# Local attention by token groups, with the masks and part of the weight fit in the first stage

## The chip, the cores and the metric

The kernel runs on the 8 cores of one Trainium2 chip. Each core runs the same program on its own share of the data and no core waits for another. The metric is the device time in microseconds of the slowest core. Three runs before the change took 525.7, 527.7 and 527.95 us; the median is 527.7 us.

## The reference

The input x has shape (4, 2048, 256). With LN a layer norm without gain or bias, the reference computes

```
x = x + local_attention(LN(x)) @ w_proj + b_proj      16 heads of 16, windows: |key - query| <= 32
x = x + (LN(x) @ CB^T) * SCB / 127 + bias
x = x + causal_attention(LN(x) with positions added to q and k) @ Wo
x = x + (LN(x) @ CB^T) * SCB / 127 + bias
```

Two cores share one of the four sequences. Both do the local part of all 2048 tokens; from the causal attention on, each has its own 1024 tokens (every second one).

## The kernel before, in words

Five phases follow each other, with a barrier of all engines between them (`barrier_and_clear`):

- **First stage** (`token_phase`, "first"): 8 groups of 256 tokens: norm, transpose, queries, keys and values. Matmuls are made exact by splitting operands into an upper and a lower part. ScalarE and VectorE cast the products into `parts` and `v_rows`, and the SP queue stores them to DRAM (L505, L509). From group 2 on SP also loads the first pieces of the query and key rows back into the tiles `query_rows` and `key_rows` (L518 waits for the stores, L157 issues), in pieces of 3/8, 2/8 and 3/8 of the tokens.
- **Window stage** (`attention_phase` with `windows`): local attention. The work is 16 groups, each 4 heads (k, 0 to 3) by 512 queries (g, 0 to 3). Before the change the order is k outer, g inner. A list of slots orders all engines: in slot n, TensorE does the score matmuls of group n - LEAD in two halves (L1150 adds the mask, L1156 the products), two pairs of "jobs" of another group, which are the scores once more with the queries as rows for the row maxima (L1218, L1223 masks, L1229 products), the values of the group one slot earlier (L1181), and the transpose of a finished group's maxima ("turn", L1270). Groups with g of 0 or 3 ("edge groups" below) need one mask matmul more per bank. With LEAD 4 and BEHIND 4, the jobs of group x stand in slot x, its turn in slot x + 1, its scores in slot x + 4, its values in slot x + 5.
- VectorE reduces each job's bank (L1390), GpSimd splits the maxima into two halves (L1449 to L1453), TensorE turns them, ScalarE copies them out (L1326), and SP places them as extra query rows by two DMAs (`place_tops`, L1057); the scores of the group wait for those (`tops_in`). ScalarE takes the exponentials (L1340) and copies the outputs with their sums out of the bank (L1316).
- Every two groups make a span (x, 0 to 7). SP sends its sums into a 128-row layout (`send_sums`, L232) and its products to `at` (`send_products`, four DMAs, L241). VectorE inverts the sums one slot later (`invert_sums`, L252, INVERT_LAG 1), SP stores the inverses to DRAM (`store_inverse`, L260) and loads them back broadcast over rows (`load_inverse`, L271), and an engine multiplies (`scale_span`, L284): GpSimd for spans 0 to 5 in the window stage, VectorE for 6 and 7 in the middle stage. All these DMAs stand on the SP queue, in its program order, between the loads of rows (L157), of values (`load_v`, L1047) and the placed maxima.
- **Window stage, start**: VectorE takes the largest entries of the causal weights (L170), TensorE turns and shares them (L177, L192), VectorE finds the fit (L183 to L209), ScalarE casts the masks and unit matrices (L1286 to L1291); only then does TensorE do its first job (`mask_set`, L1218). TensorE also transposes CB once (L1250).
- **Middle stage** (`token_phase`, "middle"): projection (L739), residual add (L554), norm, feed-forward (L743), norm, queries, keys and values of the causal layer. Every projection waits for `scaled`.
- **Causal stage** and **last stage**, which the change touches only by the placing of `proj_b` and the way `span` is written.

The job planner gives each group's jobs a due slot from LEAD and BEHIND; for the window stage the result is four jobs per slot.

## Time and profile before

| | us |
|---|---|
| median of three runs | 527.7 |
| profiled execution, slowest core | 527.72 |
| its span, core 2 | 525.9 |
| spans of the eight cores | 514.3 to 525.9 |
| TensorE busy | 430.9 (82%) |
| VectorE busy | 341.2 (65%) |
| ScalarE busy | 284.1 (54%) |
| GpSimd busy | 139.4 (27%) |

The profile is of core 2. Times count from the first instruction. By the timeline the first stage ends with its last TensorE work at 65.8 us, the window stage's last values end at 183.1, the middle stage begins at 190.5, the causal stage at about 277 and the last stage at about 498. "Granted clock" is the share of TensorE's full 2.4 GHz that was granted; 0.50 is 1.2 GHz.

### The profile page before, as it was taken

What the parts mean: (1) busy time and instruction counts of PE and PEld (TensorE: products, weight loads), DVE (VectorE), ACT (ScalarE), POOL (GpSimd) and SP (SyncE); (2) the same over time, 40 slices, a digit from 0 to 9 for tenths busy, and PEclk for the clock granted to TensorE, in tenths of its full rate; (3) what the DMA queues carried; (4) which work ended last, traced back from release to release, by engine and by line L of the source; (5) the groups of instructions that cost most, each with busy time, mean ns of one, the idle gap of its engine ahead of it and who ended that gap; (6) DMA issues with size and microseconds to landing.
All of it is one profiled execution on the core that took longest, in us unless ns stands there. A gap on an engine that the chain in (4) does not pass through costs nothing. (4 is left out here: it accounts for less than half of the span.)

```text
span 525.9 us, 14781 instructions; the slowest of 8 cores (514.3 to 525.9 us)
## 1 busy us (share of the span) xinstructions
PE 430.9 (82%) x5802; PEld 259.6 (49%) x5802; DVE 341.2 (65%) x805; ACT 284.1 (54%) x413; POOL 139.4 (27%) x297
## 2 busy tenths in 40 slices
PE   0659957987978517899988999999999999996766
PEld 0659923555646415799981333323334433432355
DVE  3635445544353015999639889998999899774065
ACT  3436551454355504655640355777776778887523
POOL 1312116331223224754200221023611010000165
PEclk9997965597698859999995569998999999999789
DMA  6687676567633341013565112332001010000012
GB/s 200 169 169 189 185 190 142 119 146 162 130 79 84 69 93 42 2 52 103 137 168 140 53 37 52 94 82 70 4 3 24 24 25 1 24 2 22 13 33 70
DMA packets 57181, 44.76 MB, mean 85 GB/s; under 512 B 14104, under 2 KB 51192, under 8 KB 57112
## 3 DMA queue, kind: packets, MB, share of 16 engines
q1 hardware_dynamic: 57112, 43.82, 34.0%
q8 instruction: 46, 0.75, 0.7%
q14 instruction: 23, 0.19, 0.1%
HBM read 26.95 MB, written 13.11 MB: 76 GB/s over the span
## 5 line engine op out<-in xcount | busy, mean ns | idle before, releaser
L1340 ACT ACTIVATE causal_probs<-causal_s_bank 128x1024 f32<-128x1024 f32 (+3 forms) x160 | 139.0, 895 | 45.0 <-PE causal_s_bank L1119 27.8
L1400 DVE TENSOR_REDUCE causal_part<-causal_m_bank 128x1 f32<-128x512 f32 x192 | 118.8, 683 | 12.0 <-PE causal_m_bank L1238 10.8
L1238 PE MATMUL causal_m_bank<-key_rows,query_rows 48*128 48x512 f16 (+1 forms) x320 | 106.6, 397 | 11.0 <-DVE causal_part L1400 4.7
L1119 PE MATMUL causal_s_bank<-query_rows,key_rows 52*128 52x256 f16 (+3 forms) x640 | 100.1, 267 | 0.9 <-DMA query_rows<-causal_top_rows 0.2
L1187 PE MATMUL causal_o_bank<-causal_probs,causal_V 128*17 128x256 f32 (+3 forms) x1280 | 93.9, 368 | 1.3 <-ACT o_sb L1316 1.1
L1396 DVE CUSTOM_DVE_ANT_0 causal_junk<-causal_m_bank,masks 128x256 bf16<-128x256 f32 (+1 forms) x128 | 63.7, 552 | 8.1 <-PE causal_m_bank L1238 7.7
L1390 DVE TENSOR_REDUCE window_part<-window_m_bank 128x4 f32<-128x512 f32 x64 | 41.0, 683 | 38.4 <-PE window_m_bank L1229 38.4
L1119 PEld LDWEIGHTS causal_s_bank<-query_rows,key_rows 52*128 52x128 f16 x640 | 37.4, 96 | 56.5 <-issue 28.0
L1238 PEld LDWEIGHTS causal_m_bank<-key_rows,query_rows 48*128 48x128 f16 x320 | 27.6, 95 | 45.3 <-DVE causal_part L1400 24.8
L284 POOL TENSOR_TENSOR at<-at,inv 64x1024 f32<-64x1024 f32 (+1 forms) x12 | 21.7, 1805 | 101.1 <-DMA inv<-attn_inv 101.1
L1340 ACT ACTIVATE window_probs<-window_s_bank 128x1024 f32<-128x1024 f32 x32 | 31.8, 1013 | 15.3 <-PE window_s_bank L1156 15.3
L1187 PEld LDWEIGHTS causal_o_bank<-causal_probs,causal_V 128*17 128x17 f32 x1280 | 21.8, 96 | 32.1 <-issue 22.4
L775 PE MATMUL first_qk_bank<-first_xT_q,qkv_a 128*128 128x256 f32 x192 | 29.5, 310 | 9.9 <-DVE first_xT_q L588 9.9
L1449 POOL TENSOR_SCALAR causal_neg<-causal_top 128x8 f32<-128x8 f32 x16 | 3.8, 238 | 125.0 <-DVE causal_top L1408 124.4
L1218 PE MATMUL window_m_bank<-window_mask_m,window_eyes 64*128 64x512 bf16 x64 | 24.3, 494 | 12.2 <-DVE window_part L1390 9.8
L775 PEld LDWEIGHTS first_qk_bank<-first_xT_q,qkv_a 128*128 128x128 f32 x192 | 27.2, 215 | 10.5 <-DVE first_xT_q L588 10.5
L1123 PE MATMUL causal_s_bank<-ident_b,causal_mask_k 64*128 64x64 bf16 x256 | 31.1, 198 | 0.0
L1326 ACT ACTIVATE window_top_rows<-window_m_bank 8x512 f16<-8x512 f32 x16 | 9.4, 587 | 39.7 <-PE window_m_bank L1270 39.6
L605 DVE SCALAR_TENSOR_TENSOR first_parts<-first_qk_bank,fit,first_parts 128x512 f16<-128x512 f32 x16 | 12.0, 751 | 25.8 <-ACT first_parts L665 25.8
L739 PE MATMUL middle_y_bank<-proj_a,at 128*128 128x256 f32 x64 | 16.9, 414 | 12.5 <-DVE at L284 12.2
L1181 PE MATMUL window_o_bank<-window_probs,window_V 128*17 128x64 f32 x1024 | 22.8, 251 | 2.8 <-issue 1.5
L252 DVE RECIPROCAL sums<-sums 128x32 f32<-128x32 f32 (+1 forms) x16 | 4.8, 299 | 29.9 <-DMA sums<-o_sb 29.9
(160 smaller groups left out, 727.0 us busy)
## 6 DMA issues: line engine op xcount, KB each, us to landing
window_V<-values SPq DMA_DIRECT2D x16, 272.0 KB, 4.0
values<-first_v_rows SPq DMA_DIRECT2D x8, 272.0 KB, 3.3
values<-middle_v_rows SPq DMA_DIRECT2D x8, 272.0 KB, 3.0
causal_V<-values SPq DMA_DIRECT2D x8, 272.0 KB, 4.7
X<-in_x SPq DMA_DIRECT2D x8, 256.0 KB, 8.7
q_parts<-first_parts SPq DMA_DIRECT2D x8, 256.0 KB, 3.3
k_parts<-first_parts SPq DMA_DIRECT2D x8, 256.0 KB, 2.8
at<-o_sb SPq DMA_DIRECT2D x32, 64.0 KB, 3.3
```

What stands on the lines that cost most here:

```text
L284: engine.tensor_tensor(at, at, w["inv"][base:base + HG * D, x % 2, 0:cols.stop - cols.start], ALU.mult).then_inc(w["scaled"], 1)
L775: last = pe.matmul(bank, w[w_qkv][:, w_half, c, i * P:(i + 1) * P], x[:, g % 2, x_half, c, :], start=(p == 0 and not middle), stop=(p == l ...
L1119: last = pe.matmul(bank[:, off:GW], KA[rows, at, PAD + kb * P:PAD + (kb + 1) * P], QA[rows, at, PAD + g * GW + off:PAD + (g + 1) * GW], st ...
L1123: last = pe.matmul(bank[:, off:off + KSTEP], mask_k[all_rows, :], w["ident_b"][all_rows, all_rows], start=False, stop=True)
L1181: last = pe.matmul(o_bank[32 * i:32 * i + VW, n * WQ:(n + 1) * WQ], V[:, g * (GW // WQ) + n, k * HG + i, :], probs[:, n_pv % PROBS, j, n * ...
L1187: last = pe.matmul(o_bank[32 * i:32 * i + VW, off:GW], V[:, kb, k * HG + i, :], probs[:, n_pv % PROBS, j, off:GW], start=first, stop=(u == ...
L1218: pe.matmul(bank[:], eyes[rows, 0:P // WQ].rearrange("p n q -> p (n q)"), mask_m[rows, 1].unsqueeze(1).broadcast_to([SIDE, TG, P]), start= ...
L1238: last = pe.matmul(bank_of("job", i + a)[:, h * n:(h + 1) * n], QA[rows, at + h, PAD + t * P:PAD + (t + 1) * P], KA[rows, at + h, PAD + c ...
L1340: act.activation(probs[:, u % PROBS, HE * half:HE * (half + 1), off:GW], s_bank[:, n_half % 2, :, off:GW], ACT.Exp, scale=exp_scale).then_ ...
L1390: ins = dve.tensor_reduce(part[:, j, t:t + TG, 0], bank[:].rearrange("p (a k) -> p a k", k=P), AX, ALU.max)
L1396: ins = dve.tensor_tensor_reduce(junk[:, n_job % 2, h * n:(h + 1) * n], bank[:, h * n:(h + 1) * n], mask_q[:, BANK - n:BANK], 1.0, LOWEST, ...
L1400: ins = dve.tensor_reduce(part[:, j, t, c:c + 1], bank[:, 0:n], AX, ALU.max)
```

## The change

The order of the window groups becomes g outer, k inner, so that a span is half of all heads of 512 tokens. Row loads then bring all heads of a piece at once (`load_block`, 16 DMAs for a piece, in the first stage for the first two pieces). The masks are cast on GpSimd and the largest weights are taken on VectorE at the end of the first stage. LEAD and BEHIND go from 4 to 3, INVERT_LAG from 1 to 3. The projections of the middle stage wait only for the spans of their own tokens, and the load of span 6's inverses moves to the head of the middle stage. The weights `proj_a` and `proj_b` are loaded in a new row order (four DMAs for two).

```diff
-LATE = 7
+LATE = 9
+BLOCK_LOADS = 2 * ROW_LOADS
+def load_block(queue, w, parts, piece, i, arrived):
+    upper, i = divmod(i, ROW_LOADS)
+    side, i = divmod(i, ROW_LOADS // SIDES)
...
+    queue.dma_start(dst[row:row + n * D, upper * pairs:(upper + 1) * pairs, PAD + first:PAD + last],
+                    src[:, side::SIDES, first:last]).then_inc(arrived, 16)
...
 def span(w, x):
+    if x < WINDOW_SPANS:
+        g, half = divmod(x, 2)
+        rows, chunks = slice(half * HG * D, (half + 1) * HG * D), slice(0, KC)
+        cols, inverse = slice(g * BANK, (g + 1) * BANK), w["inverse"][0][x]
...
+def set_window_masks(pool, w):
+    mask_q, mask_f = mask_views(w, True)
+    pool.wait_ge(w["masks_in"], 16 * 2)
+    for to, x in ((w["mask_k"], mask_f), (w["mask_m"], mask_q)):
+        pool.tensor_copy(to[:].rearrange("p a k -> p (a k)"), x).then_inc(w["window_masks"], 1)
+    for side in range(SIDES):
+        rows = slice(side * SIDE, (side + 1) * SIDE)
+        pool.wait_ge(w["window_masks"], 2 + side)
+        pool.tensor_copy(w["eyes"][rows], w["ident"][rows, rows].unsqueeze(1).broadcast_to([SIDE, BANK // WQ, WQ])
+                         ).then_inc(w["window_masks"], 1)
...
+                if middle:
+                    load_inverse(sp, w, spans_done - 2)
                 if joined:
                     send_sums(sp, w, spans_done - 1)
                     send_products(sp, w, spans_done - 1)
...
-                            for i in range(n * ROW_LOADS // of, (n + 1) * ROW_LOADS // of):
-                                load_row(sp, w, scr["qk"], 0, PIECES[piece], i, scr["first_in"][piece])
+                            loads = BLOCK_LOADS if first_phase else ROW_LOADS
+                            for i in range(n * loads // of, (n + 1) * loads // of):
+                                if first_phase:
+                                    load_block(sp, w, scr["qk"], PIECES[piece], i, scr["first_in"][piece])
...
-                if middle:
-                    scale_span(dve, w, spans_done - 2)
                 if joined:
                     invert_sums(dve, w, spans_done - 1)
...
-                        if middle and stage == "project" and g == NGR // 2 - 1:
-                            scale_span(dve, w, spans_done - 1)
+                        if middle and stage == "project" and g in (NGR // 2 - 1, NGR // 2):
+                            scale_span(dve, w, spans_done - 2 + (g == NGR // 2))
...
+                        if first_phase and g == NGR - 1:
+                            dve.wait_ge(w["late_in"], 16 * LATE)
+                            largest_of(dve, w, late_weights(w)[0], 1)
...
+                        if first_phase and g == NGR - 1:
+                            set_window_masks(pool, w)
...
-                            pe.wait_ge(w["scaled"], spans_done - 1 + (g >= NGR // 2))
+                            pe.wait_ge(w["scaled"], g // 2 * 2 + 2 if middle else spans_done - 1 + (g >= NGR // 2))
...
-    groups = [(k, g) for k in range(STEPS) for g in (range(QG) if windows else CAUSAL_ORDER[k])]
+    groups = ([(k, g) for g in range(QG) for k in range(STEPS)] if windows else
+              [(k, g) for k in range(STEPS) for g in CAUSAL_ORDER[k]])
...
-    LEAD, BEHIND, TURN = (4, 4, 1) if windows else (7, 6, 2)
+    LEAD, BEHIND, TURN = (3, 3, 1) if windows else (7, 6, 2)
...
-    INVERT_LAG = 1 if windows else 4
+    INVERT_LAG = 3 if windows else 4
...
+                later = ([(0, 0, i) for i in range(BLOCK_LOADS)] if windows else
+                         [(k, half, i) for k in range(1, STEPS) for half in range(2) for i in range(ROW_LOADS)])
...
-                load_rows(sp, w, scr["qk"], 0, PIECES[-1], scr["first_in"][-1])
+                if not windows:
+                    load_rows(sp, w, scr["qk"], 0, PIECES[-1], scr["first_in"][-1])
                 load_v(0)
...
-                    if 0 < n + 1 < QG + 0:
+                    if windows and n % QG == QG - 1 and n // QG + 1 < QG:
+                        load_v(n // QG + 1)
...
-                            if i > 1:
+                            if i > 1 and not windows:
                                 load_inverse(sp, w, x - 1)
                             send_products(sp, w, x)
-                        elif i % 2 == 0 and i:
+                        elif i % 2 == 0 and i and not windows:
                             store_inverse(sp, w, x - 1)
...
+                    if windows:
+                        for x in inverted_in(n - INVERT_LAG):
+                            store_inverse(sp, w, x)
+                        for x in inverted_in(n - INVERT_LAG - 1):
+                            load_inverse(sp, w, x)
...
-                if windows:
-                    turn_largest(pe, w, fit_bank, 1)
-                    share_largest(pe, w, fit_bank, 1)
...
                         if windows and x == HG - SIDES:
+                            turn_largest(pe, w, fit_bank, 1)
+                        if windows and x == 2 * HG - SIDES:
+                            share_largest(pe, w, fit_bank, 1)
                             turn_cb()
...
+                    for n in inverted_in(slot - INVERT_LAG):
+                        invert_sums(dve, w, SPAN0 + n)
+                    if windows and slot == 0:
+                        keep_largest(dve, w, fit_bank, 1)
+                    if windows and slot == 1:
+                        find_fit(dve, w, fit_bank, 1, C ** -0.5)
...
-                todo += [(copied_at(min(2 * x + 3, GROUPS - 1)) + 2, 1, x) for x in range(GROUPS // 2 - 2)]
+                todo += [(copied_at(min(2 * x + 3, GROUPS - 1)) + (INVERT_LAG + 1 if windows else 2), 1, x)
+                         for x in range(GROUPS // 2 - 2)]
```

## Rows read from the trace of the kernel before

**Rows 1.** Waits, 67 to 195 us: engine, line, what ended it; total, times, longest.
```profile
DVE sums L252 <- DMA sums<-o_sb: 26.6, 6, 7.5
```
**Rows 2.** Windows: stretch, each engine's busy us, granted clock, DMA share, GB/s.
```profile
40.00:66.00 26.00, 25.77 (x196) 25.57 (x196) 13.46 (x27) 15.45 (x27) 3.96 (x12) 0.90 0.71 191
69.00:103.00 34.00, 27.65 (x361) 13.97 (x365) 17.47 (x34) 11.43 (x16) 13.75 (x23) 0.50 0.64 138
103.00:184.00 81.00, 63.96 (x1961) 43.75 (x1952) 28.25 (x48) 41.64 (x56) 23.06 (x41) 0.85 0.52 112
```
**Rows 3.** Timeline, first slots of the window stage: start, duration, engine, line.
```profile
67.87 0.91 ACT L1281 ACTIVATE at<-at,scb 128x256 f32<-128x256 f32 x2 [1.46 <-PEq L141]
...
71.05 0.58 PE L1218 MATMUL window_m_bank<-window_mask_m,window_eyes 64*128 64x512 bf16 x1
...
73.87 0.61 PE L1218 MATMUL window_m_bank<-window_mask_m,window_eyes 64*128 64x512 bf16 x1 [0.79 <-DVE window_part L1390]
...
91.63 0.61 PE L1150 MATMUL window_s_bank<-window_eyes,window_mask_k 64*128 64x64 bf16 x4
...
103.88 0.39 PE L1150 MATMUL window_s_bank<-window_eyes,window_mask_k 64*128 64x512 bf16 x2
```
**Rows 4.** Timeline, slots at the full clock, by their turns and scores.
```profile
147.87 0.39 PE L1270 MATMUL window_m_bank<-ident_h,window_top_parts 128*8 128x128 f16 x4
...
152.18 0.38 PE L1270 MATMUL window_m_bank<-ident_h,window_top_parts 128*8 128x128 f16 x4 [0.16 <-POOL window_top_parts L1453]
...
166.34 0.39 PE L1150 MATMUL window_s_bank<-window_eyes,window_mask_k 64*128 64x64 bf16 x4
...
169.24 0.39 PE L1150 MATMUL window_s_bank<-window_eyes,window_mask_k 64*128 64x512 bf16 x2
```
**Rows 5.** Lines, TensorE, 103 to 184 us: busy, mean ns, idle before, releasers.
```profile
L1218 PE MATMUL window_m_bank<-window_mask_m,window_eyes 64*128 64x512 bf16 x40 | 13.5, 434 | 6.8 <-DVE window_part L1390 4.6 <-issue 2.3
```
**Rows 6.** Timeline, TensorE's idle time before an instruction that nothing shown released.
```profile
177.85 0.39 PE L1150 MATMUL window_s_bank<-window_eyes,window_mask_k 64*128 64x64 bf16 x4 [2.59 <-issue]
```
**Rows 7.** Timeline, one span's sums and one group's maxima through the SP queue.
```profile
125.59 0.58 SPq L232 DMA_DIRECT2D sums<-o_sb  x1
...
126.17 0.59 ACT L1326 ACTIVATE window_top_rows<-window_m_bank 8x512 f16<-8x512 f32 x1 [1.17 <-PE window_m_bank L1270]
...
129.99 0.35 DVE L252 RECIPROCAL sums<-sums 128x32 f32<-128x32 f32 x1 [3.74 <-DMA sums<-o_sb]
...
131.03 1.46 SPq L1057 DMA_DIRECT2D query_rows<-window_top_rows  x2
```
**Rows 8.** Chain that ended last, in order of time: start, duration, what.
```profile
501.82 1.97 DMA attn_inv<-sums
...
503.81 3.86 DMA inv<-attn_inv
```
**Rows 9.** Timeline, end of the window stage.
```profile
175.65 0.60 ACT L1316 ACTIVATE o_sb<-window_o_bank 128x512 f32<-128x512 f32 x1
...
177.14 0.60 SPq L232 DMA_DIRECT2D sums<-o_sb  x1
...
180.53 0.55 SPq L271 DMA_DIRECT2D inv<-attn_inv  x1
...
187.25 2.33 POOL L284 TENSOR_TENSOR at<-at,inv 64x1024 f32<-64x1024 f32 x1 [5.23 <-DMA inv<-attn_inv]
```
**Rows 10.** Timeline, start of the middle stage.
```profile
190.49 0.56 SPq L232 DMA_DIRECT2D sums<-o_sb  x1
...
195.26 5.45 PE L739 MATMUL middle_y_bank<-proj_a,at 128*128 128x256 f32 x16 [12.17 <-DVE at L284]
...
199.03 0.69 DVE L554 TENSOR_TENSOR X<-middle_y_bank,X 128x512 f32<-128x512 f32 x1 [2.29 <-PE middle_y_bank L739]
```
**Rows 11.** Timeline, SP queue, first stage.
```profile
30.30 6.04 SPq L505 DMA_DIRECT2D k_parts<-first_parts  x1
```
**Rows 12.** The row loads by their line: duration ns min/median/max, first and last start.
```profile
L157 SPq DMA_DIRECT2D key_rows<-k_parts x72: 309/427/2084, 44.4 to 360.1; - x72
```

133 lines of the change are left out of this document (69 added, 64 removed).

## The prediction

> **What bounds the kernel now.** I read the spans of the cores, then the page's busy shares and 40 slices, then the timeline at every barrier, and only then the stages that the change touches. TensorE has most to do over the whole span, so a gain has to appear as less idle TensorE time, a higher granted clock, or a shorter gap at a barrier. The chain of waits covers only the last 27 us and says nothing of this change; I use it for two undisturbed DMA times [rows 8].
>
> In the window stage (67.9 to 190.5 us) the reader is to see four things. (1) TensorE's first job starts at 71.05, 3.2 us after ScalarE was through the barrier at 67.87, since masks and fit come first; the first scores come at 91.63 [rows 3]. (2) From 69 to 103 the clock is 0.50, 1.2 GHz, although TensorE is busy 27.65 of 34 us; TensorE had been idle or waiting between job pairs before and in the first slots. From 103 to 184 it is 0.85 on average, which is 24 us more at the low level, and TensorE is busy 64 of 81 us [rows 2]. (3) VectorE stands 26.6 us in six waits for the DMA that brings the sums [rows 1], but TensorE waited for VectorE's reductions only 4.6 us between 103 and 184 [rows 5]. The larger number is idle time of an engine that had slack. (4) The last values end at 183.1, yet the middle stage starts at 190.49: GpSimd multiplies its last span from 187.25 on, because the inverses came through SP late [rows 9, 10]. Then TensorE waits for spans 6 and 7 until 195.26, and the first residual add is at 199.03, 8.5 us after the start [rows 10].
>
> **The sum.** It is made against the profiled execution, 527.72 us (span 525.9 and 1.8 around it), which agrees with the median of 527.7, so a difference carries over unchanged.
>
> *First stage, +1.0 us (bounds 0 and +8).* SP issues 16 more row loads beside the 16 it had, 8 more in each of the two pieces. At the median of 427 ns [rows 12] that is 6.8 us of SP in four groups of about 5 us each, and two more weight loads of about 0.5 us. The stores of queries, keys and values stand behind them, and ScalarE needs those landed two groups later. The data: a piece brings all 16 heads instead of 4. Reckoned from the tiles (96 rows of queries and keys, 8 pairs of heads, 2048 tokens, 2 bytes) all rows are 6.3 MB, 3/8 and 2/8 of it 3.9 MB; before it was a quarter. So 2.9 MB come to 40 to 66 us, where the DMA engines are busy 0.71 at 191 GB/s [rows 2]: full speed there is 269 GB/s, the new data take 11 us of it, and only 7.5 us are free. Some 3 us spill behind the barrier, where nothing needs them before slot 4. TensorE is busy 25.8 of these 26 us and the buffers are double, so I take +1. The work added to VectorE (largest weights) and GpSimd (four casts) fits in their idle time: VectorE is busy 13.5 and GpSimd 4.0 of the 26 us [rows 2]. The trace shows no cast of masks on GpSimd; its bounds are nothing and about 4 us, between two of its multiplications of 2.33 us [rows 9], with 10 us of room. If that cover failed, TensorE's first job would wait for it.
>
> *First job, -3.0 us.* With masks ready, TensorE starts about 0.2 us after the barrier, at 68.1 in place of 71.05 [rows 3]. The turn and share of the largest move behind job pairs; VectorE's short steps for them run while TensorE fills the next pair.
>
> *Lead, three slots for four.* All three are now edge groups. An edge pair takes 73.87 - 71.05 = 2.82 us [rows 3], so a slot 5.64 and three 16.9, and 0.3 for what is left of the CB transposes. First scores: 68.1 + 1.0 + 16.9 + 0.3 = 86.3, before 91.63. I keep the low clock here, as the same work ran at 0.50 [rows 2]. Two scored slots took 12.25 us to 103.88, when the clock rose [rows 3]; I take the same, so the fifth slot is done at 98.6.
>
> *The rest of the slots.* Before, from 103.88 to 183.1, 79.2 us for ten slots with jobs and five without. Now one slot more has jobs and one fewer has none: +4.3 (147.87 to 152.18) - 2.9 (166.34 to 169.24) = +1.4 [rows 4]. The reciprocals three slots behind their sums find these landed: -4.6 [rows 5]. Fewer stops should keep the clock up a little longer: -1 (bounds 0 and -6; 24 us at the low level cost about 24 x (1 - 4.3/6.1) = 7). TensorE's waits that nothing shown released are five in this stretch, 9.3 us, of which the last is 2.59 [rows 6]; the instructions are as many as before, so they stay.
>
> Three slots instead of four make a new wait. From the turn to the scores lie one slot and the turn itself, 4.7 us at full speed. The maxima need: turn 0.4, copy 0.6 and a gap of 0.1, the first of two issues 0.7 [rows 7], and the landing of a small DMA, between 2.0 (quiet) and 4.4 (125.59 to 129.99, busy) [rows 7, 8]: 3.8 to 6.2 us. Behind it on SP stand, in every second slot, sums, four products and a load of inverses, some 4.5 us, which make the next maxima about 1.4 us later: at 126.76 they were copied and SP took them at 131.03 [rows 7], when LEAD 4 still hid it. A stop lets SP catch up, so it does not come in each slot. With GpSimd's splits behind a multiplication that waits for inverses (0.16 us before a turn already [rows 4]) I take +4 in all; ends 0 and +13 (1 us in every job slot).
>
> Values end: 98.6 + 79.2 + 1.4 - 4.6 - 1 + 4 = 177.6, 5.5 us earlier than 183.1.
>
> Small landings are the size that decides here. In quiet and busy stretches this case shows 2.0 and 4.4 us [rows 7, 8]. The Trainium skill (DMA: Bandwidth & Descriptors, "Latency and other measured facts") says that a lighter HBM load makes the fixed cost of a DMA smaller, and its "Anatomy of one DMA" puts that cost at about 2.0 us. By that figure the chain of the maxima would be 3.8 us, shorter than the 4.7, and the term +4 nearly nothing: some 518.6 us. The quiet row agrees with it, the busy one does not.
>
> *The barrier behind it.* The inverses of span 5 are now stored three slots behind the sums and loaded one later, so the tail is longer after the last sums. Count from the copy of group 13's output, which ended 6.85 us before the last values (176.25 to 183.1 [rows 9]): now at 170.75. SP is about 1.8 us behind; sums 0.6, products 3.0 and the load of span 4 0.55 follow, so the store of span 5 is issued at +5.95. Its landing takes 2.0 to 4.4, I take 3.0. The inverses' landing takes 3.9 undisturbed [rows 8] to 6.7 (180.53 to 187.25 [rows 9]), I take 4.5. Then the multiplication, 2.33, and 0.9 to the barrier's end: +16.7, so 187.45 (bounds 185.8 and 191.1) in place of 190.49. Of the 5.5 us, 2.4 are given back here, since it is no longer TensorE but SP and GpSimd that end the stage.
>
> *Middle stage, -2.1 us.* The projection of the first tokens waits only for spans 0 and 1 and starts at once. But VectorE, which must add its result, first waits for the sums of span 7: they are issued behind the load of span 6, at +0.6, land at +3.6, then 0.35 for reciprocals and 1.0 for a memset: first add at +5.2 instead of +8.5. TensorE has the first group by +3.8 (199.03 - 195.26, still at the low clock [rows 10]). From the 3.3 us, 1.2 go back: VectorE's multiplication of span 6, half of GpSimd's 2.33, moves from a wait into its full stretch. If the landing is 4.4, 1.4 us less is gained.
>
> Total: -3.05 - 2.1 = -5.15, so 527.72 - 5.15 = 522.6 us. Causal and last stage are as before.
>
> **The rivals.**
> - *The window stage runs clean* (0.20). Half the row data and the values in fewer DMAs leave the DMA engines freer: landings stay near 2 us, no wait for maxima (-4), the clock stays up after 98 (-5 more), and the tail is at its lower bound (-1.6): 512 us. For it: the stretches at 0.50 behind 103 come after stops. Against it: the five waits with no releaser are untouched.
> - *Maxima too late* (0.17). Three slots are too few at the full clock, and TensorE waits in nearly each job slot, +8.5 instead of +4: 527, no change. For it: the 4.3 us for which maxima waited on SP [rows 7]. Against it: SP has less in its queue, since the row loads of three head groups are gone after slot 4.
> - *First stage stalls, slower* (0.15). The 2.9 MB fill the rings and SP's calls get stuck, as one did for 6.04 us [rows 11]. Stores then land late, ScalarE waits for its buffers and TensorE for ScalarE. It decides from the point where a store lands more than two groups (about 9 us) after its issue; with 11 us of data on 7.5 free this is near. Price 8 us and a further 0.5 for lost clock: 531. Against it: the loads are spread over four groups.
> - *The change does not do what it says* (0.05): the reciprocals still wait, or the projection does, because the order on SP puts their DMAs late. Then 4.6 or 2.1 us are missing: 527.
>
> **How the numbers follow.** The forecast has 0.43, its own range 518 to 526. The range for 8 in 10 is 512 to 531, from the first rival to the third. A measurement of this kernel tells about 0.5% (2.6 us) from no change: under 525.1 is faster, over 530.3 slower. Faster: 0.37 of the forecast's 0.43, all 0.20 of the clean case, 0.05 of the others, 0.62. Slower: 0.13 of the stalled first stage, 0.05 of the maxima, 0.18. Same: 0.20.
>
> **What would show it.** In the changed kernel's timeline: the first job within 0.5 us of the barrier; first scores 17 us later; VectorE's reciprocals without a wait; TensorE's waits before the scores' first matmul, about 4 us together; GpSimd's last multiplication ending 5 to 10 us after TensorE's last values; the first projection at the start of the middle stage and the first residual add 5 us into it. It is wrong if the last work of the first stage comes later than 68 us, if the waits before scores are over 9 us, or if the barrier comes more than 11 us after the last values.

## The result: slower by 4.3%, and where the time went

The changed kernel takes 549.1 us (median of 4 runs, 548.0 to 552.6), the kernel before 527.8 us on the same chip: a ratio of 1.043, 95% interval 1.039 to 1.047. The forecast was 522.6 us. The profiled run of the changed kernel has spans of 541 to 547 us, so the loss is in all cores alike. In some executions the cores of one die (0 to 3 or 4 to 7) run at a lower granted clock and take up to 4% longer; the ratios and intervals below leave these out, and the one profile taken in such a run, that of a1, is read by marks that both dies share. The view of the cores, changed kernel:

```profile
core 5: 540.6 us, clock 0.879
core 6: 547.2 us, clock 0.868
...
die 0 (median of its cores): 545.4 us, clock 0.879
die 1 (median of its cores): 544.8 us, clock 0.873
```

A sum over stages finds the loss. Each number below is the mean over the eight cores of the distance between two marks of the traces. A is VectorE's first operation of the window stage (from the start of the span), B TensorE's first job, C the first scores, D the end of the last values, E VectorE's first operation of the middle stage, F the first residual add, G VectorE's first operation of the causal attention, H its first of the last stage.

```
                A    A-B    B-C    C-D    D-E   E-F    F-G    G-H   H-end   span
before       63.9    3.1   20.6   91.0    7.4   9.0   77.1  221.9   26.0   520.0
changed      83.9    0.1   18.2   95.3   11.1   8.3   79.3  222.8   25.6   544.6
difference  +20.0   -3.0   -2.4   +4.3   +3.7  -0.7   +2.2   +0.9   -0.4   +24.6
```

One profile's mean is good to about 2 us: variants below with the same first stage have A from 83.5 to 85.2, and those with the same window stage C to D from 94.3 to 98.1 and D to E from 10.2 to 11.4.

The first stage, to which loads above all were added, costs 20 us. The window stage with its barrier, B to E, loses 5.6 in total, and the early masks give 3.0. Windows of the changed kernel (core 6; stretch, busy us of TensorE, its weight loads, VectorE, ScalarE, GpSimd, then granted clock, DMA share, GB/s):

```profile
40.00:66.00 26.00, 22.57 (x160) 22.34 (x160) 11.07 (x23) 11.15 (x20) 6.08 (x16) 0.86 0.91 175
66.00:86.00 20.00, 4.75 (x38) 4.36 (x36) 3.51 (x5) 4.17 (x7) 0.00 (x0) 0.80 0.74 197
86.00:104.00 18.00, 14.55 (x133) 6.61 (x134) 7.62 (x18) 4.44 (x7) 7.34 (x11) 0.50 0.32 95
104.00:199.00 95.00, 74.25 (x2137) 49.39 (x2139) 37.90 (x63) 46.92 (x62) 27.11 (x53) 0.79 0.46 99
```

Against [rows 2] look at two columns of the first line together. The DMA engines are busier (0.91 for 0.71) and yet move fewer bytes (175 for 191 GB/s). A full queue that delivers less points to a slow kind of transfer rather than to a lack of time to issue. In the second line TensorE works 4.75 us of 20. The waits of ScalarE, 40 to 88 us, of TensorE, 30 to 90, and of SyncE's queue, 20 to 90 (engine, line, what ended it; total, times, longest):

```profile
ACT first_parts L708 <- DMA q_parts<-first_parts: 19.1, 3, 7.4
```
```profile
PE window_m_bank L1279 <- PEq L142: 12.5, 1, 12.5
PE first_qk_bank L818 <- DVE first_xT_q L629: 11.5, 3, 5.1
```
```profile
SPq L554 <- DMA k_parts<-first_parts: 6.5, 2, 5.1
```

ScalarE waits for stored buffers and TensorE behind the other engines, then 12.5 us at the barrier. Two things follow each other here (means over the cores). Up to ScalarE's last work of the stage, at 76.8 us for 62.1 before, 14.7 us are lost to stores that land late. Behind it SyncE is not done: its last issue ends at 82.8 (62.8 before), 1.1 us ahead of A, which is 5.3 us more. Its row loads take 20.7 us to issue, 32 of 0.65, where 16 of 0.48 took 7.7. On core 6 the last loads and the last stores follow each other without a pause:

```profile
79.28 1.24 SPq L158 DMA_DIRECT2D key_rows<-k_parts  x2
...
82.38 0.83 SPq L541 DMA_DIRECT2D q_parts<-first_parts  x1
...
84.23 0.80 SPq L545 DMA_DIRECT2D values<-first_v_rows  x1
```

Three more views of the window stage belong to the points below: the waits of VectorE and of TensorE, and the timeline from 188 to 217 us.

```profile
DVE sums L271 <- DMA sums<-o_sb: 13.1, 2, 9.0
```
```profile
PE window_s_bank L1209 <- DMA query_rows<-window_top_rows: 13.7, 4, 5.8
```
```profile
187.32 0.79 SPq L290 DMA_DIRECT2D inv<-attn_inv  x1
...
188.15 1.34 SPq L1107 DMA_DIRECT2D query_rows<-window_top_rows  x2
...
194.29 0.61 PE L1209 MATMUL window_s_bank<-eyes,mask_k 64*128 64x64 bf16 x4 [5.76 <-DMA query_rows<-window_top_rows]
...
206.23 2.34 POOL L303 TENSOR_TENSOR at<-at,inv 64x1024 f32<-64x1024 f32 x1 [3.54 <-DMA inv<-attn_inv]
...
209.54 0.52 SPq L290 DMA_DIRECT2D inv<-attn_inv  x1
...
210.11 0.55 SPq L252 DMA_DIRECT2D sums<-o_sb  x1
...
215.87 0.35 DVE L271 RECIPROCAL sums<-sums 128x32 f32<-128x32 f32 x1 [6.26 <-DMA sums<-o_sb]
...
217.28 0.63 DVE L592 TENSOR_TENSOR X<-middle_y_bank,X 128x512 f32<-128x512 f32 x1
```

The packet records of the traces for the row loads of the first stage (packets per core x mean time, and what that takes of sixteen engines; the mean of before is over 40 to 68 us, that of the changed kernel over 40 to 86):

```
                       1,536 bytes                1,024 bytes         together
before                384 x 137 ns = 3.3 us       384 x 68 ns = 1.6      4.9 us
changed              1536 x 161 ns = 15.5 us     1536 x 70 ns = 6.7     22.2 us
```

A packet of 512 bytes of the stores beside them takes 30 ns (17 bytes per ns); a packet of 1,536 bytes of the row loads gives 9.5 bytes per ns.

### The profile page after: what moved, and what is told of

The parts are those of the page before. It is cut to its first block and busy times, and to the rows that moved or that the text cites. A ratio compares the mean times of both kernels' runs of the same rounds, so it can differ in the third digit from the quotient of the medians.

```text
span 547.2 us, 14735 instructions; the slowest of 8 cores (540.6 to 547.2 us)
## 1 busy us (share of the span) xinstructions
PE 433.8 (79%) x5802; PEld 261.3 (48%) x5802; DVE 341.6 (62%) x805; ACT 281.6 (51%) x409; POOL 141.8 (26%) x301
## 5 line engine op out<-in xcount | busy, mean ns | idle before, releaser
L1448 DVE TENSOR_REDUCE causal_part<-causal_m_bank 128x1 f32<-128x512 f32 x192 | 119.1, 683 | 13.2 <-PE causal_m_bank L1299 11.6
L1178 PE MATMUL causal_s_bank<-query_rows,key_rows 52*128 52x256 f16 (+3 forms) x640 | 101.5, 269 | 0.9 <-DMA query_rows<-causal_top_rows 0.4
L818 PE MATMUL first_qk_bank<-first_xT_q,qkv_a 128*128 128x256 f32 x192 | 31.5, 323 | 15.7 <-DVE first_xT_q L629 15.7
L1279 PE MATMUL window_m_bank<-mask_m,eyes 64*128 64x512 bf16 x64 | 24.1, 487 | 18.5 <-PEq L142 12.5
L1248 PEld LDWEIGHTS causal_o_bank<-causal_probs,causal_V 128*17 128x17 f32 x1280 | 21.8, 96 | 32.3 <-issue 22.6
L818 PEld LDWEIGHTS first_qk_bank<-first_xT_q,qkv_a 128*128 128x128 f32 x192 | 28.9, 227 | 16.7 <-DVE first_xT_q L629 16.7
L708 ACT ACTIVATE first_parts<-first_qk_bank,fit 128x512 f16<-128x512 f32 x16 | 10.9, 684 | 32.6 <-DMA q_parts<-first_parts 26.1
L782 PE MATMUL middle_y_bank<-proj_a,at 128*128 128x256 f32 x64 | 18.7, 447 | 9.7 <-PEq L142 9.7
L1209 PE MATMUL window_s_bank<-eyes,mask_k 64*128 64x64 bf16 (+2 forms) x96 | 15.1, 370 | 13.7 <-DMA query_rows<-window_top_rows 13.7
L1501 POOL TENSOR_SCALAR window_neg<-window_part 128x16 f32<-128x16 f32 x16 | 4.3, 267 | 79.3 <-DVE window_part L1438 78.7
```

Source lines behind the costliest of these rows:

```text
L782: last = pe.matmul(bank, at_tile(c, tokens_at(g) * TG + x), w[w_proj][:, c, :], start=(c == 0), stop=(c == KC - 1))
L818: last = pe.matmul(bank, w[w_qkv][:, w_half, c, i * P:(i + 1) * P], x[:, g % 2, x_half, c, :], start=(p == 0 and not middle), stop=(p == l ...
L1178: last = pe.matmul(bank[:, off:GW], KA[rows, at, PAD + kb * P:PAD + (kb + 1) * P], QA[rows, at, PAD + g * GW + off:PAD + (g + 1) * GW], st ...
L1248: last = pe.matmul(o_bank[32 * i:32 * i + VW, off:GW], V[:, kb, k * HG + i, :], probs[:, n_pv % PROBS, j, off:GW], start=first, stop=(u == ...
L1279: pe.matmul(bank[:], eyes[rows, 0:P // WQ].rearrange("p n q -> p (n q)"), mask_m[rows, 1].unsqueeze(1).broadcast_to([SIDE, TG, P]), start= ...
L1448: ins = dve.tensor_reduce(part[:, j, t, c:c + 1], bank[:, 0:n], AX, ALU.max)
```

## Experiments

The runs a1 to a9, w1, w2 and w4 have one or two times and no interval; they are read by their marks (means over eight cores), the others by their ratio too.

### The first stage: order or data?

**a1_loads_at_window_start.** The 32 loads of pieces 0 and 1 leave the first stage:

```
-                            loads = BLOCK_LOADS if first_phase else ROW_LOADS
+                            loads = 0 if first_phase else ROW_LOADS
 (start of the window stage's SyncE program)
+                    for piece in (0, 1):
+                        for i in range(BLOCK_LOADS):
+                            load_block(sp, w, scr["qk"], PIECES[piece], i, scr["first_in"][piece])
```

> The changed kernel, but no row loads in the first stage: the 32 block loads of the first two pieces are issued at the head of the window stage, ahead of the values. Both theories put the 20 us by which the first stage grew (start of the window stage, mean of eight cores 63.9 us before, 83.9 after) on these loads, so the window stage should start at 62 to 66 us. Its first job then waits for 16 DMAs of 0.6 us and a landing, 13 to 16 us. Total 540 to 545 us. If the window stage still starts after 75 us, both theories fall and the weight loads or the work added to VectorE and GpSimd are the cause.

Measured: A at 64.8, so the loads are the whole of the 20 us, by their data or by their place in SyncE's queue. But A to B becomes 21.1 us (on either die), and the time 559 us. TensorE's wait, 66 to 90 us, and the windows of the same core:

```profile
PE window_m_bank L1283 <- DMA key_rows<-k_parts: 24.0, 1, 24.0
```
```profile
76.00:80.00 4.00, 0.00 (x0) 0.00 (x0) 0.00 (x0) 0.00 (x0) 0.00 (x0) 0.50 1.10 147
80.00:84.00 4.00, 0.00 (x0) 0.00 (x0) 0.00 (x0) 0.00 (x0) 0.00 (x0) 0.50 1.09 143
```

With every engine idle and the DMA engines saturated, this core gets 143 to 147 GB/s; the eight get 131 to 172 (151 to 164 on the other die), taken from 2 us behind the first packet of 1,536 bytes to 2 us before the last. The forecast reckoned with 269.

**a2_one_piece.** Pieces (0, 3) and (3, 8) for the window stage; only the first is loaded in the first stage, four loads a group over four groups instead of eight over two.

```
+WINDOW_PIECES = (0, 3), (3, 8)
```

> The changed kernel with only the first 3/8 of the tokens' rows loaded in the first stage, four block loads a group over four groups; the other 5/8 come in slots 1 and 2 of the window stage. Theory ORDER (the stores stand on SP behind loads of 0.6 us each and behind a wait for landings, so ScalarE waits for its buffers): SP has 2.4 us of loads a group, which fits, and the wait for landings comes once; the window stage starts at 64 to 68 us. Theory DATA (the DMA engines cannot carry the rows beside the stores): 2.4 of 3.9 MB remain, so 8 to 12 of the 20 us remain, start at 72 to 76 us. Total 530 to 535 or 538 to 542 us.

Measured: A at 71.3, 559 us, between the two theories' ranges and nearer to DATA's. With 60% of the bytes and half of the issues in the first stage, 7.4 of the 20 us remain. C to D grows to 111.1, with the other 40% now loaded during it.

**a3_pool_queue.** GpSimd issues the same loads from its own queue:

```
+                                            load_block(pool, w, scr["qk"], PIECES[piece], i, scr["first_in"][piece])
```

> The changed kernel with the first stage's 32 block loads issued by GpSimd instead of SP, same data, same pieces, at about the same groups, so that no store stands behind them. ORDER: the stores leave in time, window stage starts at 64 to 70 us, unless GpSimd's own wait delays its norm steps. DATA: nothing gained, start at 80 to 86 us, DMA share still 0.9 in the second half of the stage.

Measured: A at 84.1, 551.8 us. But A alone does not decide here, as another engine now ends the stage. SyncE's last issue comes at 75.8 (82.8 in the changed kernel) and ScalarE's last work at 75.3. GpSimd has issued its last load by 77.8 on core 0 and its `DRAIN` instruction ahead of the barrier lasts 9.0 us, to 85.0; on all eight cores this drain ends 0.8 to 0.9 us before A:

```profile
L482 POOLq DRAIN  x3: 299/1391/9013, 76.0 to 544.3; - x3
```

What a3 does show is that late stores do not come from SyncE's queue: with no load on it, ScalarE's last work is still 13.2 of its 14.7 us late, and SyncE's calls for single stores are still held up:

```profile
59.48 3.44 SPq L541 DMA_DIRECT2D k_parts<-first_parts  x1
62.96 3.95 SPq L545 DMA_DIRECT2D values<-first_v_rows  x1
```

Whether the stage would end 5 us earlier without GpSimd's drain was not run.

**a4_twice_as_many.** The same bytes in 64 DMAs, cut by step instead of by half of the heads:

```
-                            loads = BLOCK_LOADS if first_phase else ROW_LOADS
+                            loads = 4 * ROW_LOADS if first_phase else ROW_LOADS
```

> The changed kernel with each block load of the first stage cut in two by heads (64 DMAs of about 0.43 us instead of 32 of 0.6 us; the same data and the same packets). ORDER: SP has 28 us of loads instead of 19, so the window stage starts some 8 us later than the changed kernel's, at 88 to 93 us. DATA: the same start, 82 to 86 us.

Measured: A at 87.8, 561 us. SyncE's issues of row loads take 28.8 us for 20.7, and these 8.1 us cost 3.9. The change itself added 13.0 us of them (20.7 for 7.7), which at the same rate makes an estimate of 6 of the 20 us, close to the 5.3 behind ScalarE's last work. Each load here writes two packets to a partition instead of four, and packets of 1,536 bytes take 162 ns (161).

From these four: some 13 to 15 us are the data, by the rate at which they run, and the 5 to 6 at the end go with SyncE's time for issues. Why are the data so slow?

### Why the rows run at 145 GB/s

**a5_sides_in_turn.** As a1, the loads to partitions 0 to 63 and 64 to 127 alternating:

```
-    side, i = divmod(i, ROW_LOADS // SIDES)
+    i, side = divmod(i, SIDES)
```

> The kernel of a1 (the changed kernel, its 32 row loads of the first two pieces issued at the start of the window stage instead of within the first), in which the loads go to partitions 0 to 63 and 64 to 127 in turn, one DMA each, instead of eight to the one side and then eight to the other. The bytes, packets and DMAs are the same. In a1 the first job came 21.1 us after the first operation of VectorE in the window stage: 16 loads (2.36 MB) had to land, 112 GB/s, packets of 1,536 bytes at 167 ns. Theory SIDES: the rate is bound on the way into the partitions that the loads in flight share (only 16 or 32 partitions of one side are written by each), so with both sides in flight the first job comes 11 to 15 us after the first operation, and these packets fall to under 125 ns. Theory SOURCE: what is slow is the reading from memory or the eight cores together, so it stays at 19 to 22 us. Beside these sentences, one from the Trainium skill, SBUF — State Buffer, Door 1: The DMA port swizzle: a transfer's bandwidth depends on how many ports its partitions reach, and partitions 0 to 31 reach eight of them; by that rule theory SIDES would hold.

Measured: A to B 21.2 (21.1 in a1), though the cores spread from 16.4 to 25.1 us (19.5 to 23.3 in a1). Packets of 1,536 bytes, those of piece 0 on all eight cores, take 151 ns (165).

**a6_odd_stride.** The changed kernel with longer scratch rows:

```
-(2, HALVES, D, H // 2, tokens), F16, kind="Internal").ap()
+(2, HALVES, D, H // 2, tokens + 160), F16, kind="Internal").ap()[..., 0:tokens]
```

> The changed kernel, in which the scratch rows in memory that the row loads read lie 4,416 bytes apart instead of 4,096 (160 unused tokens behind each row); bytes, packets, DMAs and their order stay. In the changed kernel the window stage's first operation comes at 83.9 us (mean of the cores; before 63.9), and packets of 1,536 bytes take 161 ns. Theory STRIDE: rows a power of two apart fall on few places of the memory, which is why these reads are slow; then the packets fall under 110 ns, the first operation comes at 68 to 74, and the time falls by 10 to 16 us from the changed kernel's. Theory TOGETHER: the eight cores and the stores of the stage share what the memory gives, whatever the addresses; the first operation stays at 82 to 86, the packets at 145 to 170 ns.

Measured: A at 81.4 (83.9), packets of 1,536 bytes 140 ns (161), 550.1 us. A small part, 2.5 us, where profiles of one and the same first stage differ by up to 1.7.

**a7_dense_source.** As a1, each load reading one dense stretch (other data, as its expectation says):

```
-                    src[:, side::SIDES, first:last]).then_inc(arrived, 16)
+                    dense).then_inc(arrived, 16)
```

> The kernel of a1 (the 32 loads of the first two pieces at the start of the window stage), in which each load reads one dense stretch of the scratch instead of pieces of its rows: the same bytes, packets and destinations, other data (the scores are therefore not those of the reference). In a1 and in a5 the first job came 21.1 us behind the first operation of VectorE, for 2.36 MB, packets of 1,536 bytes at 148 to 167 ns. Theory STRIDE: with a dense source the first job comes 9 to 14 us behind. Theory TOGETHER, or the destination: it stays at 19 to 22 us, and what is left as the cause is the eight cores reading at once or the writing of 16 and 32 short rows.

Measured: A to B 18.4 us (21.1). The addresses that are read are worth 2.5 to 2.7 us in both runs; both results lie between the two theories' ranges, close to TOGETHER.

**a8_all_partitions** and its control **a8c_same_again.** The rows of piece 0 are read a second time at the window stage's start, in a8 one packet to each of 64 or 128 partitions, in a8c where they belong, four to each of 16 or 32:

```
+        queue.dma_start(dst[rows, at, PAD + first:PAD + last],
+                        src[:, side::SIDES, first:last].rearrange("r a t -> (r a) t")).then_inc(arrived, 16)
```

> The changed kernel, in which SyncE at the start of the window stage waits until all rows of the first two pieces have landed and then reads those of the first piece once more (16 loads, 2.36 MB, the same sources and packets of 1,536 bytes), written one packet to a partition over 64 or 128 partitions instead of four to a partition over 16 or 32; the first job waits for them (the rows are then in other places, so the scores are not those of the reference). Theory PARTITIONS: the loads are slow because each writes so few partitions; then the first job comes 9 to 14 us behind VectorE's first operation of the stage, and the packets take under 105 ns. Theory TOGETHER: reading by eight cores at once sets the rate; then it comes 18 to 22 us behind, as in a1 (21.1). Beside these sentences, from the Trainium skill, SBUF — State Buffer, Door 1: The DMA port swizzle: partitions 0 to 15 reach four ports and 104 GB/s, 0 to 31 eight and 189 GB/s; with a third of the bytes in loads of 16 partitions and two thirds in loads of 32, that makes an estimate of 148 GB/s for the mix, where a1's trace shows 143 to 147.

> The control of a8_all_partitions: the same wait and the same 16 loads once more at the start of the window stage, but written where they belong, 16 or 32 partitions each. Either theory: the first job comes 17 to 21 us behind the first operation (in a1, where 16 more loads stand behind them in the queue, it was 21.1), packets at 140 to 167 ns.

Measured: A to B 15.5 us in a8, 22.7 in a8c; the packets that are read again take 104 and 179 ns, mean of eight cores. Windows of a8, core 6:

```profile
88.00:92.00 4.00, 0.00 (x0) 0.00 (x0) 0.00 (x0) 0.00 (x0) 0.00 (x0) 0.50 0.99 202
92.00:96.00 4.00, 0.00 (x0) 0.00 (x0) 0.00 (x0) 0.00 (x0) 0.00 (x0) 0.50 1.09 297
```

and of a8c, core 6:

```profile
92.00:96.00 4.00, 0.00 (x0) 0.00 (x0) 0.00 (x0) 0.00 (x0) 0.00 (x0) 0.50 1.09 139
96.00:100.00 4.00, 0.00 (x0) 0.00 (x0) 0.00 (x0) 0.00 (x0) 0.00 (x0) 0.50 1.13 127
```

The same bytes from the same addresses by all eight cores at once: 297 against 127 to 139 GB/s on this core. Over the eight, from 2 us behind the first of these packets to 2 us before the last, it is 224 to 294 in a8 and 131 to 175 in a8c. The way they are written decides. (The sizes came out above what was expected: 15.5 us for 9 to 14 in a8, of which the 16 issues take 8.5 on core 0, and 22.7 us and 179 ns for 17 to 21 and 140 to 167 in a8c; a8's 104 ns are just under its 105.) Theory TOGETHER falls, since eight cores reading together got more than 200 each.

**a9_two_queues.** As a1, ScalarE's queue issuing the loads to partitions 64 to 127 beside SyncE's:

```
+                            load_block(act, w, scr["qk"], PIECES[piece], i, scr["first_in"][piece])
```

> The kernel of a1 with the loads to partitions 64 to 127 issued by ScalarE's queue and those to partitions 0 to 63 by SyncE's, at the same time; bytes, packets and sizes stay. Theory PARTITIONS: with loads to both sides truly in flight together, which a5 (sides in turn on one queue) did not bring, twice as many partitions are written at a time: the first job comes 11 to 16 us behind the first operation instead of 21.1. Theory TOGETHER: it stays at 19 to 22 us.

Measured: A to B 22.6 us, packets 163 ns, 134 to 142 GB/s (core 4). Writing to both sides at once gives nothing. So the form of a single load decides: one packet each to 64 or 128 partitions, or four each to 16 or 32. For the count of partitions speaks a4, where two packets instead of four to each of 16 or 32 changed nothing; one packet to each of so few was not run. The Trainium skill (SBUF — State Buffer, "Door 1: The DMA port swizzle") lets the bandwidth hang on how many ports the partitions reach. Its 104 and 189 GB/s for 16 and 32 partitions make an estimate of 148 for this mix, which the 143 to 147 of a1's core 5 agree with. The expectation of a5 was wrong to read from this rule that loads to both sides would add up: the page's "Can I just issue two DMAs to hit both halves?" measured +6% for two DMAs to the two halves at once, and a9, with nothing gained, agrees.

### The window stage

**w4_reciprocals_next_slot.** The changed kernel with a lag of one (SyncE leaves the last load of inverses to the middle stage, as in the changed kernel):

```
-    INVERT_LAG = 3 if windows else 4
+    INVERT_LAG = 1 if windows else 4
```

> The changed kernel with the reciprocals of the window stage one slot behind the copies of the sums, as before the change, instead of three. From the first scores to the end of the values it takes 95.3 us in the changed kernel (91.0 before), and the middle stage starts 11.1 us behind that (7.4 before). In b2 and b3 the lag of three alone, on the traversal of before, left 13.1 to 15.9 us at the end and took 2.7 to 3.6 us off the middle. Theory LAG: the longer end is the lag's: with one slot it falls to 7 to 8.5 us, and the middle grows by 2 to 4 us to 97 to 99. Theory TRAVERSAL: the end is set by the last group's two halves and stays at 10 to 11.5 us.

Measured: D to E 4.3 us (11.1), C to D 100.6 (95.3), E at 207.1 (208.6). The lag of three takes some 5.3 us out of the middle and adds 6.8 at the end: together it wins nothing. The time was 550.9 us.

**w1_lead4.** The changed kernel with four slots:

```
-    LEAD, BEHIND, TURN = (3, 3, 1) if windows else (7, 6, 2)
+    LEAD, BEHIND, TURN = (4, 4, 1) if windows else (7, 6, 2)
```

> The changed kernel with its jobs four slots ahead of the scores, as before the change, instead of three. In the changed kernel TensorE waits 13.7 us for maxima (four times, core 6) and the stretch from the first scores to the end of the values takes 95.3 us; the lead takes 18.2 us (20.6 before). Theory LEAD: one slot more gives each group's maxima about 5 us more to land; the waits fall under 4 us, the stretch to 90 to 92, while the lead grows to 20.5 to 22: the time falls by 0 to 3 us. Theory TRAVERSAL: the stretch stays over 94 because values, rows and spans of two halves come in another order; the lead grows all the same and the kernel loses 2 to 3 us.

Measured: C to D 84.0 us (95.3), B to C 24.6 (18.2), D to E 16.2 (11.1); E at 209.0 (208.6). 554.9 us. TensorE's waits from 100 to 190 us (core 4) have no row for maxima any more (mean of the cores 0.2 us, 13.0 in the changed kernel):

```profile
PE window_o_bank L1242 <- issue: 6.1, 4, 2.2
PE window_m_bank L1279 <- DVE window_part L1438: 4.8, 10, 1.0
```

So theory LEAD holds for the middle, and more strongly than forecast (84.0 for 90 to 92), yet the stage ends when it did: 11.3 us won in the middle, 6.4 paid at the lead and 5.1 at the end.

**w2_inverse_loads_moved.** The loads of inverses behind the maxima, and in the middle stage behind the last span's sums:

```
                    for x in placed_in(n):
                        place_tops(x)
+                    if windows:
+                        for x in inverted_in(n - INVERT_LAG - 1):
+                            load_inverse(sp, w, x)
```

> The changed kernel, in which SyncE issues each load of reciprocals (256 KB) behind the stores of the maxima instead of ahead of them, and in the middle stage behind the sums and products of its last span instead of ahead. In the changed kernel TensorE waits 13.7 us (four times) for maxima (core 6), and the first residual add of the middle stage comes 8.3 us behind its start (mean of the cores). Theory QUEUED: these small transfers are late because a load of 256 KB was issued 1 to 2 us ahead of them and fills the same 16 rings. Then the waits for maxima fall under 4 us, the stretch from the first scores to the end of the values falls from 95.3 to 91 to 92, the first residual add comes 5 to 6 us behind the start, and the kernel gains 5 to 7 us (542 to 544). Theory CHAIN: the two transposes, the copy and the store of the maxima are simply as long as the slots that the lead of three leaves them; then the waits stay over 10 us, the stretch at 94 to 96, and only the first residual add moves.

Measured: E to F 3.7 us (8.3), so that small transfer was late because of the 256 KB ahead of it. But the waits for maxima stay (12.9 us, four, core 6), C to D is 98.6, D to E 13.3, F to G 84.7 (79.3), 566.5 us. What E to F won was lost behind F. QUEUED holds in the middle stage alone; in the window stage CHAIN does. Why F to G grew was not followed up.

### The parts without the new loads, on the kernel before

**b1_masks_and_fit.** Early masks and weight search alone:

```
+                        if first_phase and g == NGR - 1:
+                            set_window_masks(pool, w)
```

> The kernel before with one part of the change alone: the masks and the small identities of the window stage are cast on GpSimd behind the first stage's last group, and the search for the largest weight is done there too; the traversal, the row loads, the lead of four and the reciprocals are those of before. If this part is worth what the changed kernel's trace shows (the first job 0.1 us behind the first operation of VectorE in the window stage against 3.1), the time falls by 3 us to 524 to 525.5 and the first stage stays as long as before (first operation of the window stage at 63.9). Rival: ScalarE's casts were hidden by the row loads of the first piece or the start of the first job is given back at the lead; then it stays at 527 to 528.

Measured: A at 64.4, A to B 0.1 us, and C to D 93.8 (91.0), E at 186.4 (186.0). The two times that can be compared are 529.7 and 528.7 us, with 526.3 to 532.9 for the kernel before beside them, and no interval can be given. By the marks the 3 us at the first job are paid back in the stage; the times neither confirm nor refute it.

**b2_reciprocals_later.** b1 with `INVERT_LAG = 3` and the stores and loads of inverses behind it.

> The kernel of b1 with another part of the change: in the window stage the reciprocals come three slots behind the copy of the sums instead of one, their stores and loads after them. The traversal is that of before. In the trace of before VectorE waits 27.8 us in six places for the sums inside the window stage (core 6). Theory HIDES: this wait delays the reductions of the jobs, and through them TensorE; with it gone the stretch from the first scores to the end of the values falls from 91.0 to 85 to 88 and the time to 519 to 522. Theory IDLE: VectorE has the time to wait, TensorE is held by its own clock and by ScalarE's exponentials; the stretch stays at 90 to 91.5, and the time is that of b1 within 1 us.

Measured: ratio 1.010 (1.002 to 1.018). C to D 91.1, 2.7 less than in b1, D to E 15.9 (7.3 in b1). Neither theory had the end.

**b3_last_reciprocals_early.** b2 with one slot for the last two spans:

```
+            return 1 if windows and x >= GROUPS // 2 - 3 else INVERT_LAG
```

> The kernel of b2 (that before, with masks and weight search made early and reciprocals three slots behind the copies), in which the last two spans of the window stage keep the distance of before, one slot. In b2 the values ended 2.7 us earlier than in b1, yet the middle stage's first operation came 15.9 us behind them instead of 7.3. Theory TAIL: that was the round trip of the last reciprocals; the distance falls back to 7 to 8 us, the middle stage begins at 183 to 184.5 (mean of the cores; 186.0 in the kernel before, 191.9 in b2), and the time is 2 to 3 us under that of the kernel before. Rival: the late reciprocals of the other spans pile up at the end and the distance stays over 11 us; then the time is 0 to 5 us above.

Measured: ratio 1.0006 (0.997 to 1.004). C to D 90.2, D to E still 13.1: the rival holds.

**b4_odd_stride.** b3 with the longer scratch rows of a6.

> The kernel of b3 with scratch rows 4,416 bytes apart instead of 4,096. In the kernel before, packets of 1,536 bytes take 140 ns between 40 and 66 us while the stage's clock is 0.90. Theory STRIDE: its loads and stores land sooner, the window stage's first operation comes at 60 to 62.5 instead of 63.9, and waits for values and rows in the window stage shrink: 3 to 6 us under b3. Theory TOGETHER: nothing, within 1.5 us of b3.

Measured: ratio 1.001 (0.997 to 1.006), A at 63.4. With a quarter of the rows loaded in the first stage, their rate costs nothing.

**b7_lead_three.** b3 with three slots, and one slot of lag for the last three spans:

```
-    LEAD, BEHIND, TURN = (4, 4, 1) if windows else (7, 6, 2)
+    LEAD, BEHIND, TURN = (3, 3, 1) if windows else (7, 6, 2)
```

> The kernel before (traversal and row loads as they were), with the masks and the weight search made in the first stage, the jobs three slots ahead, and the reciprocals of the first four spans of the window stage three slots behind while the last three keep one slot, the last of them loaded at once. b1 showed the first job 3 us earlier but the same time in the end; b3 a middle 3.6 us shorter and an end 5.7 us longer than the kernel before, together no change (ratio 1.0006). Theory ADDS UP: with the end back at 7 to 8.5 us and the lead 2.4 us shorter, the middle stage starts at 181 to 183.5 instead of 186.0, and the ratio is 0.990 to 0.995. Rival GIVEN BACK: the window stage is held by something that runs through all of it, so that what is gained at its start returns as waits for maxima and for values; the middle stage starts at 185 to 188 and the ratio is 0.998 to 1.004.

Measured: ratio 1.023 (1.018 to 1.027), slower than either theory. B to C 14.8 us (20.6 in b3), but C to D 111.8 (90.2). TensorE's waits (core 6, 100 to 212 us) and the window of core 5:

```profile
PE window_s_bank L1189 <- DMA query_rows<-window_top_rows: 16.1, 5, 6.2
...
PE window_m_bank L1309 <- POOL window_top_parts L1480: 9.3, 1, 9.3
```
```profile
84.00:193.00 109.00, 80.15 (x1996) 51.50 (x1995) 35.83 (x60) 43.61 (x57) 29.23 (x54) 0.69 0.52 106
```

With the stops the granted clock is lower too: from C to D 0.74 in the mean of the cores, 0.82 in b3. No version was shown to beat the kernel before.

## Why the prediction was wrong, point by point

- **First stage, +1.0 us (bounds 0 and +8): the step that failed.** It measured +20.0, beyond its bound. The bytes were right, the rate was not. "Full speed there is 269 GB/s" took 191 GB/s over a share of 0.71 [rows 2], a mean over stores, value rows and few row loads, and priced the new bytes by it: 11 us. The row loads' own packets give 22.2 - 4.9 = 17.3 us of sixteen engines, on 7.5 us free. That is 9.8 us which cannot fit. The packets of the loads that were there before took 137 and 68 ns already, and at this price the 1,152 new ones of each size need 14.8 us of sixteen engines: the term could have been read from the trace of before. The waits of ScalarE and SyncE above, 19.1 and 6.5 us on core 6, are the path from late stores to idle engines. A second size in the same term was wrong: "at the median of 427 ns" 16 loads more were 6.8 us of SyncE, and with four packets to a partition they made 13.0 more, which go with the 5.3 us that SyncE needed behind all others. The other 5 of the 20 us stay open.
- **The rival "first stage stalls"** was right in its mechanism of late stores and waiting buffers, and wrong in size (8 us). SyncE's calls did get stuck, single stores for up to 3.9 us (1.5 before), but they did so with the row loads on another queue as well (a3): what fills up is the DMA engines, by the rate. "TensorE is busy 25.8 of these 26 us, so I take +1" read a busy engine as cover; it is none once its inputs are late.
- **First job, -3.0 us:** measured -3.0. But by the marks of b1 it is worth nothing at the end of the stage on the kernel before.
- **Lead, 16.9 + 0.3 us behind the first job:** measured 18.2.
- **Reciprocals, -4.6 us in the window stage:** their waits fell from six [rows 1] to two, and w4 puts the gain in the middle at 5.3 us. That size was right. At the end the sum gave back 2.4 us for the longer tail; w4 puts it at 6.8, so that the lag of three by itself wins nothing.
- **Clock, -1 us:** it did not rise: 0.79 between 104 and 199 us on core 6 where core 2 had 0.85 [rows 2], and 0.80 for 0.82 from C to D in the mean of the cores; TensorE had stopped for maxima four times in this stretch.
- **Waits for maxima, +4 (ends 0 and +13):** measured 13.7 us on core 6 and 13.0 in the mean (9.2 to 16.9), at the upper end. w1 confirms the cause, the lead of three, and prices it at 11.3 us in the middle. From the first issue to the landing the sum had 2.7 to 5.1 us; from 188.15 to TensorE's start at 194.29 it is 6.1. The 2.0 us that the prediction took from the Trainium skill (DMA: Bandwidth & Descriptors, "Anatomy of one DMA") are stated there for DMAs that GpSimd issues, and these are SyncE's.
- **Barrier:** forecast 9.85 us behind the last values, measured 11.1. The cause is as said: b2 and w4 move this distance with the lag.
- **First residual add, 5.2 us into the middle stage:** measured 8.3. The load of span 6 goes out at 209.54 and the sums at 210.11 (before, no load stood ahead of them [rows 10]); their reciprocals start at 215.87. w2 undoes that, with 3.7 us.
- **Total from B to E:** forecast 187.45 - 69.1 = 118.35, measured 124.6 (before 119.0). Without the first stage's 20.0 of 24.6 us the changed kernel would still have been 4.6 us slower.

All three signs that the prediction named for being wrong came: the first stage's work ended after 68 us, the waits before the scores passed 9, and the barrier came more than 11 us behind the last values.

## What to carry to other kernels

Price added transfers by the packets of their own kind: same partitions, same size, and read at a time when the queue is full. Price their issues by loads of the same form. A mean rate over a stretch hides a slow kind, and a rise of DMA share with a fall in GB/s gives it away. A stage whose slots form a ring of several engines answers an earlier start, a shorter lead or a longer lag mostly by moving the wait: judge such an edit by where the stage ends (E above), not by the stretch it shortens. And where a control moves work to another engine (a3), look which engine ends the stage before reading its length.

## What the runs showed of the hardware that I had not expected

- Loads of 16 or 32 partitions with four packets of 1,536 bytes to each ran at 127 to 147 GB/s a core in the windows shown (a1, a8c), those of 64 or 128 partitions with one each at up to 297 (a8), eight cores at once in both. Two packets to a partition instead of four took as long each (a4: 162 ns, 161).
- Two queues, one to each half of the partitions, changed nothing (a9: 134 to 142 GB/s).
- Source rows 4,416 bytes apart instead of 4,096 brought 1,536-byte packets from 161 to 140 ns (a6); a dense source took 2.7 of 21.1 us (a7).
- GpSimd, whose last row load was issued at 77.8, was in its `DRAIN` until 85.0 (a3, core 0).
- A transfer of 16 KB issued 0.6 us behind one of 256 KB on the same queue had landed 5.8 us after its issue; without it ahead, the add that waits for it came 4.6 us sooner (w2).
